# Two head groups' attention scores issued as one burst over four row tiles, all softmax exponentials read from SBUF, and the filler matmuls outside the recurrence taken out

**Profile.** The page is one execution under the profiler, slowest core; times in us unless marked ns, Lnnn a source line. Parts: engine busy times, 40 slices in busy tenths (PEclk is TensorE's granted clock), DMA queues, the critical chain, the costliest instruction groups (busy, mean ns, idle before and its releaser), DMA issues.

```text
span 249.1 us, 5756 instructions; the slowest of 8 cores (247.6 to 249.1 us)
## 1 busy us (share of the span) xinstructions
PE 223.1 (90%) x2097; PEld 146.4 (59%) x2097; DVE 144.9 (58%) x522; ACT 145.4 (58%) x524; POOL 20.3 (8%) x60
## 2 busy tenths in 40 slices
PE   6999999989999889899999999898989989988881
PEld 3556576457656457566666666555569656646551
DVE  0446676766785757676766956636530576456532
ACT  2156775168776486577876732276449658319630
POOL 7000011100021101000000213110200000010011
PEclk9999999999999999999999999999999999999997
DMA  6999999960000000000000000000000000000000
GB/s 107 255 319 278 152 309 346 339 284 5 0 4 3 1 0 3 0 3 1 4 0 3 0 3 3 0 4 0 3 0 3 0 0 3 1 0 4 3 0 20
DMA packets 3489, 15.33 MB, mean 62 GB/s; under 512 B 512, under 2 KB 2176, under 8 KB 2560
## 3 DMA queue, kind: packets, MB, share of 16 engines
q1 hardware_dynamic: 3456, 14.90, 20.5%
HBM read 14.83 MB, written 0.07 MB: 60 GB/s over the span
## 4 chain that ended last, share of the span: by engine, by line
PE 51%; DVE 19%; ACT 15%; issue 8%; POOL 3%; DMA 2%; SPq 0%; POOLq 0%; ACTq 0%; DVEq 0%
ACT probs L1119 11%; PE scores L837 11%; PE turned L855 10%; PE mixed L875 8%; PE chain_ps L894 6%; DVE minus_max L1224 3%; PE scores L894 3%; DVE probs L1219 3%; PE turned L784 2%; DMA w_l<-in_w_l 2%; ACT probs_t L1132 2%; POOL rstd L774 2%; PE scores L1013 2%; PE turned L1015 2%; DVE stats L1247 2%
## 5 line engine op out<-in xcount | busy, mean ns | idle before, releaser
L1119 ACT ACTIVATE probs<-probs,minus_max 128x256 f32<-128x256 f32 x96 | 47.5, 496 | 24.3 <-DVE minus_max L1219 24.3
L855 PE MATMUL turned<-ident_in,probs 128*128 128x128 f32 x336 | 47.4, 279 | 5.4 <-ACT probs L1119 4.9
L1119 ACT ACTIVATE probs<-scores,minus_max 128x256 f32<-128x256 f32 (+1 forms) x80 | 35.0, 457 | 27.5 <-DVE minus_max L1224 27.5
L784 PE MATMUL turned<-filler 128*128 128x384 bf16 x208 | 44.2, 334 | 2.0 <-POOL filler L747 1.2
L855 PEld LDWEIGHTS turned<-ident_in,probs 128*128 128x128 f32 x336 | 36.3, 141 | 15.9 <-issue 11.0
L1132 ACT ACTIVATE probs_t<-turned 128x512 f32<-128x512 f32 (+1 forms) x57 | 31.1, 572 | 9.0 <-PE turned L855 8.9
L1224 DVE TENSOR_REDUCE minus_max<-scores 128x2 f32<-128x512 f32 (+1 forms) x40 | 23.3, 632 | 15.7 <-PE scores L837 15.6
L1234 DVE COPY probs_t<-turned 128x512 f32<-128x512 f32 (+1 forms) x31 | 20.8, 672 | 17.0 <-PE turned L855 16.7
L1219 DVE CUSTOM_DVE_ANT_0 probs<-scores,bias 128x256 f32<-128x256 f32 x64 | 23.2, 420 | 11.3 <-PE scores L837 11.2
L784 PEld LDWEIGHTS turned<-filler 128*128 128x128 bf16 x208 | 20.1, 102 | 14.8 <-issue 5.8
L770 POOL TENSOR_TENSOR variance<-moments,eps 128x1 f32<-128x1 f32 x21 | 4.1, 194 | 223.1 <-DVE moments L1249 223.1
(11 more groups left out here) (226 smaller groups left out, 313.5 us busy)
## 6 DMA issues: line engine op xcount, KB each, us to landing
bias<-in_bias SPq DMA_DIRECT2D x4, 2048.0 KB, 30.8
w_l<-in_w_l SPq DMA_DIRECT2D x2, 1024.0 KB, 16.8
rows<-in_rows SPq DMA_DIRECT2D x1, 1728.0 KB, 16.9
rows<-in_rows SPq DMA_DIRECT2D x1, 448.0 KB, 5.8
w_l<-in_w_l SPq DMA_DIRECT2D x1, 384.0 KB, 14.8
w_l<-in_w_l SPq DMA_DIRECT2D x1, 320.0 KB, 5.5
w_l<-in_w_l SPq DMA_DIRECT2D x1, 192.0 KB, 5.3
w<-in_w SPq DMA_DIRECT2D x1, 192.0 KB, 17.3
```

The costliest lines, as they stand in the source:

```text
L784: pe.matmul(warm_bank[bank], filler[:, 0:P], filler[:, :], start=bank != MIXED_BANK, stop=True, skip_group_check=True)
L855: last = pe.transpose(turned[:, half, q * S + c * P:q * S + (c + 1) * P], probs[gi % 2][:, 2 * half + q, c * P:(c + 1) * P], ident[:, :])
L1119: last = act.activation(probs[gi % 2][:, pos, 0:seen], src, ACT.Exp, bias=minus_max_of(a, s, m, slice(pos, pos + 1)), scale=-1.0 if a.adde ...
```

**Old kernel.**

| what | value |
| --- | --- |
| time, median of 3 runs | 250.87 us (250.53 to 251.09) |
| profiled execution, slowest core (core 2) | span 249.1 us |
| spans of the 8 cores | 247.6 to 249.1 us |
| PE busy | 223.1 us (90%) |
| DVE busy | 144.9 us (58%) |
| ACT busy | 145.4 us (58%) |
| mean granted TensorE clock, by core | 0.993 to 0.999 |

**Reference program.**

```python
def _mha(x, kv, Wq, Wk, Wv, mask, causal):          # layer 0: self (causal), then cross
    ...
    energy = jnp.einsum('bhsk,bhtk->bhst', Q, K)
    energy = jnp.where(cols >= lengths, -jnp.inf, energy)
    if causal:
        energy = jnp.where(cols[None, :] > cols[:, None], -jnp.inf, energy)
    score = jax.nn.softmax(energy / sqrt(dk), axis=-1)
    out = jnp.einsum('bhst,bhtk->bhsk', score, V) * m
# layer 1: self with mask and a (16, 256, 256) bias, cross with a bias, feed-forward of 512
# layer 2: cross attention of 8 heads, then the recurrence:
def step(s, u_t):
    s = jax.nn.silu(s @ A.T) + u_t
    return (s, s)
# layer 3: self (causal) and cross attention, feed-forward of 512
```

**Modification.** The scores of two neighbouring groups of one job (eight heads) are issued together. The two groups use row tiles 0 to 3 and banks 0 to 3 at once; before, a group used two row tiles and two banks. The burst waits until the maxima of both earlier groups are taken, where before a group waited for the exponentials of the group before last. A step that takes its product in one of the four scores banks now waits for the same. DVE now handles every attention in one way: it adds a tile to the scores (bias, causal mask or zeros), writes the negated sum to SBUF and takes the row extreme, one head at a time and with a signal for each. ACT reads the exponential's input from SBUF for all groups. The causal mask of layer 0 comes from that added tile and no longer from a matmul. The maxima and exponentials are now a part of their own in the plan ("core"). The strings that place steps and choose the engine of the copies (`FILLS`, `PAIRS`, `EARLY`, `KEPT`) are new, and the filler strings are zeros. The 8 fillers at the start of the kernel and those in the recurrence stay.

```diff
-        self.added = bias is not None or layer == "l3"
-        self.masked = mask in ("causal", "target")
+        self.masked = mask == "target"
...
+        self.cored = cored if bank != LANES_BANK else 0
...
+            before, ready, turned, kept = next(self.fills).split("/")
+            self.fill(before)
+            if self.scored == at:
+                self.scores()
+            if self.cored == at:
+                self.core()
             n, m = self.groups[at]
-            if ahead == at + 1 and ahead < len(self.groups) and next(self.early) == "1":
-                self.scores(ahead)
-                ahead += 1
+            self.offer(at)
+            self.fill(ready)
...
+    def offer(self, at):
+
+
+        if self.cored == at + 1 < self.scored and next(self.early) == "1":
+            self.core()
+        if self.cored == self.scored < min(at + 3, len(self.groups)) and self.known(self.scored) and next(self.pairs) == "1":
+            self.scores()
+            if self.cored == at + 1 and next(self.early) == "1":
+                self.core()
...
         bank = self.idle_bank()
-        self.freed[group] = [self.last_in.pop(b) for b in scores_banks(group) if b in self.last_in]
+        self.freed[group] = [self.last_in.pop(b) for b in range(LANES_BANK) if b in self.last_in]
         self.part("scores", group, bank)
-        self.held.add(group)
+        self.held |= {group, group + 1}
+        self.scored += 2
 
     def bank(self):
 
 
-        idle = [b for parity in range(2) if all(g % 2 != parity for g in self.held) for b in scores_banks(parity)]
+        idle = list(range(LANES_BANK)) if self.cored == self.scored else []
...
 FILLERS1 = (
-    "405002a011004100000050000000080000020200000100004000400102610270610000000000000000000000000002000120"
-    "00003002030810002001000500010000000008100000000000000000000000000000001000000000000000009000010201b2"
-    "0500a08170000000081a0000031220225")
+    "0000000000")
...
+        def added_to(a, s, m, pos):
+
+            if a.bias is not None:
+                return pair_bias[a.bias, s][:, m, pos * S:(pos + 1) * S]
+            return added_l3[a] if a.layer == "l3" else causal[:, S - a.seen(s):] if a is L0S else zeros[:, :]
...
             def core_scores(n, m):
+
                 a, s = plan.jobs[n]
                 gi = plan.base[n] + m
                 if m == 0:
 
                     steps_done(plan.operands(n, 0))
                 if gi == 0 and ph == 1:
-                    pe.wait_ge(consts_cast, 2)
+                    pe.wait_ge(consts_cast, 1)
                 if gi >= 2:
 
-                    pe.wait_ge(sig["probs_ready"], 2 * (gi - 1))
+                    pe.wait_ge(sig["max_ready"], 4 * gi)
                 for st in plan.freed[gi]:
 
                     product_taken(st)
-                bank = scores_banks(gi)[0]
                 seen = a.seen(s)
                 masked = a.masked
-                if a is L0S:
-                    for u in range(2):
-                        pe.matmul(scores[:, bank + u, :].rearrange("p (v k) -> p v k", v=2)[:, :, seen - P:seen],
-                                  ident16[:, :], diagonal[:, :].unsqueeze(1).to_broadcast([P, 2, P]),
-                                  start=True, stop=False, skip_group_check=True)
-                elif masked:
-                    for u in range(2):
-                        pe.matmul(scores[:, bank + u, :].rearrange("p (v k) -> p v k", v=2), ident16[:, :],
+                if masked:
+                    for bank in range(LANES_BANK):
+                        pe.matmul(scores[:, bank, :].rearrange("p (v k) -> p v k", v=2), ident16[:, :],
                                   target[:, s, :].unsqueeze(1).to_broadcast([P, 2, S]),
                                   start=True, stop=False, skip_group_check=True)
-                by_tile = sorted(a.group(m), key=lambda place: place[1])
+                heads = [(2 * w + u, v, i, j) for w in range(2) for u, v, i, j in a.group(m + w)]
+                heads.sort(key=lambda place: place[1])
                 if a.lengths is not None:
-                    for u, v, i, j in by_tile:
+                    for bank, v, i, j in heads:
                         rows_of = slice(ROW_TILE * i, ROW_TILE * (i + 1))
                         h = ROW_TILE * i + j
-                        pe.matmul(scores[:, bank + u, v * S:v * S + seen],
+                        pe.matmul(scores[:, bank, v * S:v * S + seen],
                                   ident16[rows_of, h:h + 1].to_broadcast([ROW_TILE, P]),
                                   length_mask[a.lengths][rows_of, 0:seen], start=(v == 0 and not masked), stop=False,
                                   skip_group_check=True)
-                for u, v, i, j in by_tile:
+                for bank, v, i, j in heads:
                     rows_of = slice(ROW_TILE * i, ROW_TILE * (i + 1))
-                    last = pe.matmul(scores[:, bank + u, v * S:v * S + seen], queries[a, s][rows_of, j, :],
+                    last = pe.matmul(scores[:, bank, v * S:v * S + seen], queries[a, s][rows_of, j, :],
                                      keys[a][rows_of, 0:seen], start=(v == 0 and not masked and a.lengths is None),
                                      stop=True, skip_group_check=True)
-                last.then_inc(sig["scores_ready"], 1)
+                    if v == 1 and bank % 2 == 1:
+                        last.then_inc(sig["scores_ready"], 1)
...
+                if st.cored > 0:
+
+                    pe.wait_ge(sig["max_ready"], 4 * st.cored)
...
             def core_exp(n, m):
                 a, s = plan.jobs[n]
                 gi = plan.base[n] + m
-                if gi >= 2:
-
-                    act.wait_ge(sig["turned_ready"], 2 * (gi - 1))
                 seen = a.seen(s)
                 for pos in range(4):
-                    if pos % 2 == 0:
-
-                        act.wait_ge(sig["max_ready"], 2 * gi + pos // 2 + 1)
-                    if not a.added:
-                        src = scores[:, 2 * (gi % 2) + pos // 2, (pos % 2) * S:(pos % 2) * S + seen]
-                    else:
-                        src = probs[gi % 2][:, pos, :]
-                    last = act.activation(probs[gi % 2][:, pos, 0:seen], src, ACT.Exp,
-                                          bias=minus_max_of(a, s, m, slice(pos, pos + 1)), scale=-1.0 if a.added else 1.0,
+
+                    act.wait_ge(sig["max_ready"], 4 * gi + pos + 1)
+                    out = probs[gi % 2][:, pos, 0:seen]
+                    last = act.activation(out, out, ACT.Exp, bias=minus_max_of(a, s, m, slice(pos, pos + 1)), scale=-1.0,
                                           accum_out=sums[s][:, head(a, m, pos):head(a, m, pos) + 1])
                     if pos % 2 == 1:
                         last.then_inc(sig["probs_ready"], 1)
...
                 src = scores[:, 2 * par:2 * par + 2, :].rearrange("p u (v k) -> p (u v) k", v=2)[:, :, 0:a.seen(s)]
                 if a.bias is not None:
                     need(f"bias{a.bias}{s}")
-                if a.added:
-                    if gi >= 2:
-
-                        dve.wait_ge(sig["turned_ready"], 2 * (gi - 1))
-
-                for half in (slice(0, 2), slice(2, 4)):
-                    if a.added:
-                        for pos in range(half.start, half.stop):
-                            last = dve.tensor_tensor_reduce(
-                                probs[par][:, pos, :], src[:, pos, :],
-                                added_l3[a] if a.bias is None else pair_bias[a.bias, s][:, m, pos * S:(pos + 1) * S], -1.0, HIGHEST, ALU.add, ALU.min,
-                                accum_out=minus_max_of(a, s, m, slice(pos, pos + 1)))
-                    else:
-                        last = dve.tensor_reduce(minus_max_of(a, s, m, half), src[:, half, :], axis=AX.X, op=ALU.max, negate=True)
-                    last.then_inc(sig["max_ready"], 1)
+                elif a is L0S:
+                    need("consts")
+                elif a.layer != "l3":
+                    dve.wait_ge(values_cleared, 2)
+                if gi >= 2:
+
+                    dve.wait_ge(sig["turned_ready"], 2 * (gi - 1))
+                for pos in range(4):
+                    dve.tensor_tensor_reduce(probs[par][:, pos, 0:a.seen(s)], src[:, pos, :], added_to(a, s, m, pos), -1.0, HIGHEST,
+                                             ALU.add, ALU.min, accum_out=minus_max_of(a, s, m, slice(pos, pos + 1)))\
+                        .then_inc(sig["max_ready"], 1)
```

More of the change, by code:

```diff
@@ L193, with __init__ @@
 class Step:
-    def __init__(self, name, lane, job, counts, bank, before):
+    def __init__(self, name, lane, job, counts, bank, before, cored):
         self.name, self.lane, self.job = name, lane, job
+        self.cored = cored if bank != LANES_BANK else 0
         self.bank = bank
@@ L262, in __init__ @@
         self.bank = [0.0] * (LANES_BANK + 1)
-        self.half_exp, self.exp, self.kept = {}, {}, {}
```

(110 more changed lines are left out.)

**Outcome.** Slower: a run takes 2.1% more time than it did.

The change made the kernel slower: 256.14 us (255.96 to 256.75) against 250.98 us (250.53 to 251.12) in the same runs, a ratio of 1.021 (95% interval 1.019 to 1.023). The forecast was 243.5 us with a range of 234 to 252 us. In some executions of any kernel the cores show a lower granted clock and a time some per cent longer; ratios leave these out.

What follows compares the result with a forecast made beforehand. The chain through each group of heads (scores, maximum, exponential, transpose, values) was taken to set the end, no engine being full of needed work there; 6 + 3 - 2 = 7 us off, predicting 243.5 us, range 234 to 252 us.

Steps and rivals of the forecast that it cites:

- Half of the score time goes: Score matmuls on the chain: two groups on four row tiles take about as long as one did, so 13 of 27 us go.
- The gain of 6 us from it: Part of the 13 us score saving counted, as bursts need four free banks and a pair's first group waits for nearly the whole burst.
- the 13 us of score time: Half of the 27 us that score matmuls hold on the chain, expected to go with two groups on four row tiles.
- Maxima and exponentials unchanged: Maxima hardly change in cost, exponentials keep their length; the first exponential can start about 0.2 us sooner.
- Fillers out, a gain of 3 us: Leaving out fillers into the transposes' banks gives back their place on the chain, up to 5 us, 3 counted.
- the loss at 2 us: Allowance for a lower clock, above all in serial layer-norm stretches, and for steps that now wait on shared banks: 2 us.
- The way to the other side: Clock falls for long stretches of both phases, costing some 17 us, time about 256 us; slower by over 0.2% had chance 0.19.

**Why the prediction was wrong.**

**The main cause.** The kernel got slower because leaving out the fillers cost it TensorE's full clock. In the changed kernel the mean granted clock fell from 0.993 and more to between 0.85 and 0.88 by core; with 252 fillers put into the idle time of the same order, the clock was at 0.99 and more again and the time 236.2 us in place of 256.1 us. So the missing fillers cost 19.9 us. The changed order with its own fillers is 14.8 us below the kernel before (236.2 against 251.0 us), and the net is the 5 us measured.

**Half of the score time goes: right.** The forecast was that eight heads on four row tiles take as long as four did on two. They took 1.15 us against 1.13 us, and on the chain that ends last the scores went from 11% of 249.1 us, 27 us, to 7% of 233.5 us, 16 us, once the clock was back. The Trainium skill, page "TensorE: Matmul & The Clock Gate", Part 3, says that matmuls on different row tiles run at the same time in the array; the traces agree, since the same eight heads took 2.32 us once the second half had to wait for the first.

**The gain of 6 us from it: too small.** I halved the 13 us of score time that the chain would lose, for the wait on four free banks and for the first group's wait on the burst. But a burst of eight heads takes no longer than one group of four did (1.15 against 1.13 us), so the first group doesn't wait longer, and the chain lost 11 us of score time. All in all the changed order, with fillers, brought 14.8 us. The overlap is a needed part of it: with the halves of each burst kept apart, fillers in, the kernel took 251.1 us, just as before the change. That rise of 14.9 us is no measure of the overlap's own worth, as the scores then held 44 us of the chain, against 27 us before the change. What the other parts of the change brought by themselves (banks given free at the maxima, sums and maxima by head, the new places of the steps, and 252 fillers in place of 286) isn't shown, as none was run alone. The fillers' part may not be small: in the traces they held 8 to 13 us of the chain before, by core, and 3 to 7 us with the 252.

**Maxima and exponentials unchanged: about right.** The 80 heads whose maxima had been taken two at a time, in 23.3 us, now take 17.3 and 9.4 us; DVE's busy time stayed (144.9 and 143.9 us). An exponential took 490 ns on average, where one read from PSUM had taken 457 ns and one from SBUF 496 ns. ACT's busy time went from 145.4 to 150.4 us. Its share of the chain grew from 15% to 28% in the kernel with fillers put back, beside PE's 36%; what ACT's 5 us more cost isn't shown.

**Fillers out, a gain of 3 us: wrong, and the step that failed.** I read the fillers on the chain (2% of the span) as their price, and their absence as a saving. The price was at most 8 us on the slowest core, all fillers on its chain taken together; their worth was the clock. I put the loss at 2 us, for a lower clock in the serial stretches and for steps that wait on the shared banks, and it was 19.9 us over all stages. A warning stood in the profile: the last stretch of the kernel before had a clock of 0.94, the only one below 1.00, and the fillers' busy time (44.2 us into one buffer, 13.6 us into another) was a quarter of PE's 223.1 us. How far the clock would fall could not be read from that; it took a run. The Trainium skill, page "TensorE: Matmul & The Clock Gate", says under "What's actually happening" that "the default state is throttled, and activity releases the throttle". That the clock is back at 0.99 with the fillers agrees. But a busy PE in the profile doesn't ensure it: in the kernel before with its fillers left out, the clock stayed at 0.50 through 25 us of which PE was busy 22.80 us.

**The way to the other side: named, given 19%, and it came true.** I described a lower clock on a fifth of PE's time on the chain, a cost of 17 us, and a time of 256 us. The clock was at half for about a quarter of the span, and the time was 256.1 us. That the time agrees is luck: 17 us more than the forecast's 243.5 us is about 261 us and not 256 us, the clock cost 19.9 us, and the gain beside it was 14.8 us. (The forecast itself is off in the same way, though by less: 250.9 us less 7 us is 243.9 us.) What went wrong was to price this as an unlikely end while the diff took away every filler but the 8 at the start and those of the recurrence, the one thing in the kernel that kept PE busy between its bursts.

**The old order lost more because its clock was low for longer.** The kernel before the change, with its fillers left out and nothing else, took 297.5 us, over 40 us more; the changed kernel lost 19.9 us. Its mean clock was 0.74 to 0.75, so about half of its 287 us (twice 1 - 0.745), some 146 us, were at half speed, against some 66 us in the changed kernel. That is 0.3 us lost for each us at half speed in both (46.3 of 146, 19.9 of 66). With fillers, PE holds 51% of the chain in the old order and 36% in the new one, yet no lower cost per us at half speed shows. Why the clock was low for longer in the old order, the runs don't explain.

**What to carry to other kernels.**

Matmuls that compute nothing can be what holds TensorE at full speed: before taking them out, look at how much of PE's work in each stretch they are, and price the matmuls on the chain at half clock as a likely outcome and not as an unlikely one; here each us at half speed cost 0.3 us. When a change moves or shortens needed PE work, fit the fillers anew to the new order's idle gaps; here that turned a loss of 2% into a gain of 6%. And judge an order change at an equal clock, or two effects of opposite sign pass for one small one.

**What was not expected of the hardware.**

- A busy TensorE can stay at half speed. In the old order without fillers PE was busy 22.80 of 25 us (15 to 40 us) with a granted clock of 0.50 throughout. In the changed kernel's recurrence it was busy without a gap from 186 us on and ran at 0.50 until the clock rose in the window of 191 to 192 us. What kind of activity would have raised it sooner isn't settled by these runs.
- Matmuls on different row tiles pass each other. With the four heads of row tiles 0 and 1 issued first, two for each tile, and those of tiles 2 and 3 behind them, a burst still took 1.16 us, and the first records on the four tiles start within 0.04 us of each other, where the next ones follow 0.16 us or more later. Had the second head of a tile held back what is issued behind it, the burst would have been longer, as the 2.32 us with a wait between the halves show. The Trainium skill, page "TensorE: Matmul & The Clock Gate", says in Part 3 that matmuls start and end strictly in program order; for whole matmuls on different row tiles this measurement speaks against it, and decides.
- A TensorE at half speed at the end of one phase was still paid for in the next: the recurrence, with its own fillers and no edit, went from 10.1 to 12.9 us between its first and last matmul (11.4 to 13.0 us by core), and with the fillers ahead of it put back it took 10.1 us again.
